# Three columns of one tile by single byte-addressed transfers, and transposes in TensorE's transpose mode

## The edit

A third field of tile 14 is taken out of GpSimd's list and gathered by single transfers: 288 from SyncE and 96 from ScalarE in place of 192 and 64. VectorE computes the byte address of each row ahead (row number times 33, then shifted left by 2), and each transfer takes a range of 132 bytes at that address, where before it took a row of the table by its number, copied to a fresh register. Register loads bring 32 addresses at a time and not 16. The transposes of direct pieces and of the last field use `transpose` in place of a matmul with the identity.

```diff
-    SINGLES = [(TILES - 2, 0), (TILES - 2, 1)]
-    BATCH = 16
+    SINGLE_TILE = TILES - 2
+    SINGLES = [(SINGLE_TILE, i) for i in range(3)]
+    BATCH = 32
...
+        row_bytes = rows_dram.rearrange("n r -> (n r)").unsqueeze(0).bitcast(U8)
+
         def fetch_singles(engine, start, stop):
             numbers = [engine.alloc_register(f"number{b}") for b in range(BATCH)]
             for j, (t, i) in enumerate(SINGLES):
                 engine.wait_ge(single_made[j], 16)
                 for first in range(start, stop, BATCH):
-                    engine.load(numbers, single_row[:, j * P + first:j * P + first + BATCH])
+                    engine.load(numbers, single_at[:, j * P + first:j * P + first + BATCH])
                     for b in range(BATCH):
-                        engine.dma_start(direct[first + b:first + b + 1, t, i, :],
-                                         rows_dram[bass.ds(engine.snap(numbers[b]), 1), :]).then_inc(single_landed[j], 16)
+                        byte = bass.RuntimeValue.of_register_unchecked(numbers[b], min_val=0, max_val=4 * F * V * ROW)
+                        engine.dma_start(direct[first + b:first + b + 1, t, i, :].bitcast(U8),
+                                         row_bytes[:, bass.ds(byte, 4 * ROW)]).then_inc(single_landed[j], 16)
...
-            sp.wait_ge(direct_made, 2)
-            for j, (t, i) in enumerate(SINGLES):
-                sp.dma_start(single_row[:, j * P:(j + 1) * P], direct_row[:, t, i:i + 1]).then_inc(single_made[j], 16)
+            sp.wait_ge(single_counted, 1)
+            for j in range(len(SINGLES)):
+                sp.dma_start(single_at[:, j * P:(j + 1) * P], single_byte[:, j:j + 1]).then_inc(single_made[j], 16)
...
             make_direct(slice(HT, TILES), idx[:, HT:TILES, S:F])
+            dve.wait_ge(direct_made, 2)
+            step(nc.vector.tensor_scalar(single_word[:], direct_row[:, SINGLE_TILE, 0:len(SINGLES)], float(ROW), None,
+                                         ALU.mult))
+            settle()
+            nc.vector.tensor_scalar(single_byte[:], single_word[:], 2, None, ALU.logical_shift_left
+                                    ).then_inc(single_counted, 1)
...
                     for j in range(tiles):
-                        last = nc.tensor.matmul(xt[k % 2][0:D_ROWS, j * P:(j + 1) * P], lhsT=direct_wide[:, t + j, :],
-                                                rhs=ident[:], start=True, stop=True)
+                        last = nc.tensor.transpose(xt[k % 2][0:D_ROWS, j * P:(j + 1) * P], direct_wide[:, t + j, :],
+                                                   ident[:])
                 elif kind == "field":
                     pe.wait_ge(last_field_squared, 1)
-                    last = nc.tensor.matmul(xt[k % 2][0:ROW + 1, 0:P], lhsT=last_field[:], rhs=ident[:],
-                                            start=True, stop=True)
+                    last = nc.tensor.transpose(xt[k % 2][0:ROW + 1, 0:P], last_field[:], ident[:])
```

More of the change, by code:

```diff
@@ L11 @@
 U32 = mybir.dt.uint32
+U8 = mybir.dt.uint8
 ALU = mybir.AluOpType
@@ L86, in deepfm_kernel @@
     LAST_LAND = slice(D1 - E, D1 + E + 1)
-    SINGLES = [(TILES - 2, 0), (TILES - 2, 1)]
-    BATCH = 16
+    SINGLE_TILE = TILES - 2
+    SINGLES = [(SINGLE_TILE, i) for i in range(3)]
+    assert (1 + F * V) * ROW < 1 << 24
+    BATCH = 32
     BY_ACT = 32
@@ L179, in deepfm_kernel @@
         direct_row = sb("direct_row", [P, TILES, DIRECT], U32)
-        single_row = sb("single_row", [1, len(SINGLES) * P], U32)
+        single_word = sb("single_word", [P, len(SINGLES)], U32)
+        single_byte = sb("single_byte", [P, len(SINGLES)], U32)
+        single_at = sb("single_at", [1, len(SINGLES) * P], U32)
         capped = sb("capped", [P, NH, S, HT])
@@ L314, in deepfm_kernel @@
         w1_field_loaded = sem("w1_field_loaded")
+        single_counted = sem("single_counted")
         single_made = [sem(f"single_made{j}") for j in range(len(SINGLES))]
```

## The program it belongs to

```python
e = fm_emb[f_ix, idx]                        # 2048 x 26 x 16
s = e.sum(axis=1)
fm_out = fm_bias + lin_w[f_ix, idx].sum(axis=1) \
       + 0.5 * ((s * s).sum(axis=-1) - (e * e).sum(axis=(1, 2)))
d = dnn_emb[f_ix, idx].reshape(B, F * E)     # 2048 x 416
h = relu(d @ W1 + b1)                        # 64
h = relu(h @ W2 + b2)                        # 32
dnn_out = (h @ W3 + b3)[:, 0]
return sigmoid((stack([fm_out, dnn_out], axis=1) @ Wf + bf)[:, 0])
```

## Baseline

| | |
|---|---|
| median of 3 runs | 147.47 us (147.47 to 148.53) |
| the profiled execution's own time | 147.96 us |
| its span in the profile | 146.1 us |
| busy: DVE, POOL, PE, ACT | 114.3, 104.1, 80.3, 33.9 us |
| indirect DMAs of POOL (L410) | 61 direct, 45 columns, 1 last field |
| share of the chain that ended last | POOL 58%, issue 20%, PE 15% |
| granted TensorE clock | full in all 40 slices |

### One profiled run, no edit

The page is one execution under the profiler, slowest core; times in us unless marked ns, Lnnn a source line. Parts: engine busy times, 40 slices in busy tenths (PEclk is TensorE's granted clock), DMA queues, the critical chain, the costliest instruction groups (busy, mean ns, idle before and its releaser), DMA issues.

```text
span 146.1 us, 2584 instructions
## 1 busy us (share of the span) xinstructions
PE 80.3 (55%) x454; PEld 56.1 (38%) x455; DVE 114.3 (78%) x421; ACT 33.9 (23%) x75; POOL 104.1 (71%) x121
## 2 busy tenths in 40 slices
PE   0010000003303030018999999999899979999792
PEld 0000000002202020016887666776667656766441
DVE  3699999999999998499666997989699759855231
ACT  3300000000000000003233535335443534334341
POOL 5877777777777777777777777777777777777600
PEclk9999999999999999999999999999999999999999
DMA  3233211111111111111111111111111111111000
GB/s 75 18 59 63 43 14 19 17 15 14 13 17 13 14 14 14 19 16 19 14 14 14 15 17 18 12 14 14 14 16 14 21 14 14 18 16 13 12 7 2
DMA packets 7745, 2.82 MB, mean 19 GB/s; under 512 B 5863, under 2 KB 7703, under 8 KB 7725
## 3 DMA queue, kind: packets, MB, share of 16 engines
q0 software_dynamic: 3424, 1.81, 11.4%
q10 hardware_dynamic: 2864, 0.44, 1.7%
q1 hardware_dynamic: 1437, 0.37, 1.4%
HBM read 2.60 MB, written 0.01 MB: 18 GB/s over the span
## 4 chain that ended last, share of the span: by engine, by line
POOL 58%; issue 20%; PE 15%; DMA 3%; ACT 1%; DVE 1%; DVEq 0%
POOL direct L410 36%; POOL pool L410 22%; PE xt L909 5%; PE sums L950 4%; DMA direct<-in_rows,direct_row 2%; PE end_bank L962 1%; DMA idx_first<-in_r_idx 1%; PE end_bank L970 1%; PE xt L897 1%; PE sums L934 1%; PE sums L920 1%; PE tables L976 1%; ACT h L1044 1%; ACT ends L1050 1%; PE sums L942 0%
## 5 line engine op out<-in xcount | busy, mean ns | idle before, releaser
L410 POOL DMA_INDIRECT direct<-in_rows,direct_row x61 | 58.7, 962 | 19.3 <-issue 18.3
L410 POOL DMA_INDIRECT pool<-in_rows,pool_row x45 | 42.5, 944 | 13.7 <-issue 13.7
L1039 ACT COPY x<-xt 114x512 f32<-114x512 f32 (+3 forms) x37 | 19.2, 519 | 47.2 <-PE xt L897 26.4
L909 PE MATMUL xt<-to_sample,pool 128*114 128x256 f32 x106 | 28.4, 389 | 0.1
L950 PE MATMUL sums<-x,w_win 114*82 114x256 f32 x106 | 27.3, 378 | 0.0
L782 DVE TENSOR_SCALAR to_sample<-tables,sample 128x256 f32<-128x256 f32 x53 | 25.1, 474 | 0.0
L909 PEld LDWEIGHTS xt<-to_sample,pool 128*114 128x114 f32 x106 | 17.6, 177 | 6.9 <-issue 3.1
L950 PEld LDWEIGHTS sums<-x,w_win 114*82 114x82 f32 x106 | 15.8, 151 | 5.8
L780 DVE TENSOR_SCALAR tables<-tables,got_field 128x6 f32<-128x6 f32 x53 | 11.8, 223 | 5.1 <-issue 2.6
L897 PE MATMUL xt<-ident,direct_wide 128*114 128x128 f32 x32 | 6.9, 346 | 15.7 <-DVE direct_wide L819 13.8
L631 DVE TENSOR_TENSOR to_slot<-slot_i,tables 128x3072 bf16<-128x3072 uint32 x4 | 13.4, 3343 | 0.0
(11 more groups left out here) (148 smaller groups left out, 116.5 us busy)
## 6 DMA issues: line engine op xcount, KB each, us to landing
direct<-in_rows SPq DMA_DIRECT2D x192, 0.1 KB
direct<-in_rows ACTq DMA_DIRECT2D x64, 0.1 KB
direct<-in_rows,direct_row POOLq DMA_INDIRECT x61, 2.4
pool<-in_rows,pool_row POOLq DMA_INDIRECT x45, 2.4
w_win<-in_W ACTq DMA_DIRECT2D x17, 24.0 KB
idx<-in_r_idx SPq DMA_DIRECT2D x1, 208.0 KB, 3.3
w_rows<-in_W SPq DMA_DIRECT2D x1, 88.0 KB
single_row<-direct_row SPq DMA_DIRECT2D x2, 0.5 KB
```

The source lines that it names most:

```text
L410: nc.gpsimd.indirect_dma_start(out=rows, out_offset=None, in_=rows_dram, in_offset=bass.IndirectOffsetOnAxis(ap=numbers, axis=0)).then_inc ...
L909: last = nc.tensor.matmul(xt[k % 2][0:X_ROWS, j * SPAN:(j + 1) * SPAN], lhsT=pool[:, v, TURN], rhs=to_sample[:, m % AHEAD, j, :], start=Tr ...
L1039: nc.scalar.copy(x[k % 2][0:rows, 0:width], xt[k % 2][0:rows, 0:width]).then_inc(x_kept, 1)
```

## Forecast, written ahead of the run

GpSimd's indirect DMAs were taken to pace most of the kernel, and a TensorE and ScalarE chain the tail from about 119 us. Transpose savings of 0.25, 0.15, 0.15 and 0.1 gave 147.47 - 0.65 = 146.8 us, range 145.7 to 148.6.

## On the chip

Slower: a run takes 1.6% more time than it did.

The change took the kernel to 150.35 us (median of 4 runs, 149.71 to 150.97) against 148.0 us before (4 runs, 147.47 to 148.64); the ratio is 1.0161, 95% interval [1.0114, 1.0209]: slower, where 146.8 us were forecast. The profiled execution took 149.71 us, its span is 146.7 us against 146.1.

A forecast was written before the change was run, and what follows sets the result against it.

The forecast's parts named there:

- the sum: Whole kernel: 147.47 - 0.65 = 146.8 us, from transpose savings of about 0.25, 0.15, 0.15 and 0.1 us.
- the tail: From about 119 us on: a chain of TensorE and ScalarE, so most of GpSimd's saved 1.25 us becomes slack.
- The transposes' sizes: Three chain transposes of 0.66, 0.45, 0.43 us give back about 0.25, 0.15, 0.15; last field's about 0.1; first perhaps partly lost.
- the 0.4 forecast for its three transposes: In the tail: savings of about 0.15 and 0.15 us on the chain and 0.1 for the last field's transpose.
- The 0.65 us forecast for the whole: Whole kernel: the total saving taken off 147.47 us, all from transposes.
- The third column of transfers: Tile 14's third field leaves GpSimd's list: only its last five DMAs move up 1.25 us, no longer setting the end.
- the work on the address: SyncE's 0.43 us per transfer, 0.225 of it issue: much of the rest goes, leaving 0.30 us each.
- the forecast 118: SyncE's queue: 288 transfers at 0.30 us and nine loads of up to 2.4 us end near 118 us.
- the forecast deadline of 136 us: Tile 14's single transfers must be in by about 136 us; ScalarE's copy of it starts at 136.49.
- The danger named: SyncE's queue: address work stays, 0.43 us per transfer, ends at 145 us, kernel about 155; slower by over 1%: chance 0.15.

## Looking back

### Why the prediction was wrong

**The main cause.** The change made TensorE faster in a stretch where it then had to wait for GpSimd's DMAs. The transposes in transpose mode brought it 1.45 us earlier to the wait for tiles 12 and 13, whose rows came 0.30 us later than before; it stood idle there for 2.67 us where it had stood 0.92, and the granted clock fell from 2.4 to 1.2 GHz for about 3.4 us just as the tail, where TensorE sets the time, began. With the transposes alone the kernel took 151.02 us, with the single transfers alone 147.98, and with the whole change and eight idle-filling matmuls ahead of that wait 147.60. Taking about 2 us of other matmuls out of the kernel before, without any of the change, made it slower in the same way: 150.46 us against 148.89.

**The step that failed** is the sum. It said that the tail is a chain of TensorE and ScalarE from 119 us on, which is right for the kernel before, and that the transposes on it give back 0.25, 0.15, 0.15 and 0.1 us, which treats every row as one at full clock. It asked whether time saved at 119 us would be lost to slack, but not what happens to the time that twelve earlier transposes save between 65 and 118 us. That time had no way to reach the end; it piled up as idle time before the wait that GpSimd's DMAs set, and the sum put the price of that at nothing. From its first transpose at 65 us to the start of its last group ahead of this wait TensorE takes 52.68 and 52.35 us in the two kernels with all their work and matmul transposes, and 51.24, 50.62 and 50.88 in the three with the transpose mode. In the profiles the fall costs 1.71 + 1.20 us for two groups of work that take 0.86 us each at full clock. The other three runs of the change have longer spans than the profiled one: 147.7 to 148.4 us at mean clocks of 0.963 to 0.977, against 146.7 at 0.988. From 2 x (1 - 0.97) x 147.7 one can estimate some 9 us at the low level in such a run, where the profile has 3.4; where the rest lies no trace here shows.

**Not all of the loss is the clock's.** Three of the four runs of the change took 2.9 to 3.2 us more than their span and one 1.7, while the 19 runs of the kernel before took 1.7 to 1.9 us more. If its four runs that go with the result did so too, their median span is about 146.2 us (an estimate) against 147.75, so that some 1.5 of the 2.35 us lost lie in the span, where the clock acts, and the rest outside it, which nothing here explains. In the kernels with the transposes alone and with less work the loss stands in the spans: three of the four runs of each took only 1.7 to 2.0 us more than their spans, and these are 148.2 to 149.9 us, where the runs of the kernel before with a mean clock of 0.99 or more have 145.6 to 147.2.

**The transposes' sizes**, forecast as savings of 0.25, 0.15 and 0.15 us and 0.1 for the last field, were about right. On the chain the second and third went from 0.45 to 0.30 and from 0.43 to 0.28 us. The last field's row went from 0.34 (its share of the chain with matmul transposes) to 0.11, but the matmuls right behind it take longer: from its start to ScalarE's next instruction it is 1.00 us for 1.16. The first went, at full clock, from 0.66 to 0.40, and this was lost altogether: with the hole filled the chain runs through a column's DMA until 125.3 us. The Trainium skill ("TensorE: Matmul & The Clock Gate", section "Terms") lists the transpose mode as four times faster for float32; what these rows show is one instruction for two, and two thirds of the time on a chain of dependent work. In a dense stretch at full clock the next group starts 0.22 us after two of them (70.15 to 70.37), for 0.44 with matmuls (71.86 to 72.30), which is half and not a quarter.

**What the change gives with the clock kept** is read from the profiles of two kernels: the whole change with the filler (147.60 us) and the change with matmul transposes (147.98 us). From the column's unit at about 126 us to the last sigmoid the one takes 143.83 - 126.42 = 17.41 us, the other 143.84 - 125.96 = 17.88, so the tail is 0.47 us shorter, near the 0.4 forecast for its three transposes. The 0.65 us forecast for the whole were never there to see, since the 0.25 of the first transpose was absorbed.

**The third column of transfers**, which was expected to bring almost nothing since only DMAs with slack stand behind it, was judged rightly: the kernel with it alone can't be told from the kernel before, 0.9965 [0.991, 1.002]. Of the work on the address less went than forecast: the fused register operation of 44 ns is gone, the move of 29 ns stays, and a transfer takes (124.3 - 12.8 - 8 x 2.12) / 287 = 0.33 us on SyncE, for 0.43 before and 0.30 forecast; a load of 32 registers takes 2.12 us for 1.23 of 16. SyncE ends at 124.5 us, not at the forecast 118, and the forecast deadline of 136 us holds.

**The danger named** was the wrong one. It was looked for in SyncE's queue, which might have come too late with its transfers, while the slowdown came from the part of the change that only removes work. A rule that was not weighed is that of the Trainium skill ("TensorE: Matmul & The Clock Gate", section "Why this matters for your kernels"): it asks to avoid idle gaps of TensorE between bursts of matmuls if the throughput is not to drop. The traces agree in kind, though the clock fell here behind gaps somewhat shorter than the rule warns of: in the profiles, idle stretches of 0.92 to 1.33 us at this place show no fall behind them, those of 2.43 to 2.71 us one each. The Trainium skill also says (same page, "Part 4: PE-mode transpose") that the transpose mode isn't counted as activity in the way of matmuls. That isn't needed for the fall, as the clock fell around plain matmul transposes as well, once there was less work before them.

**Open.** The kernel before had a mean clock below 0.99 in 9 of 19 runs, though the idle stretch of its profile is only 0.92 us; whether the stretch was longer in those runs no trace shows. Its own gain from a filler was not tried, and neither was a filler elsewhere, so what part of the 147.60 us is owed to helping an old weakness and not only to undoing the new one isn't settled.

### What to carry to other kernels

When work comes off an engine that isn't the bottleneck, look for the next wait on that engine that another one sets: the saving gathers there as idle time. On TensorE such a stretch can be worse than the work that it replaces, because the clock can be at half rate when the late input arrives, so work out the new length of the idle stretch and look at the granted clock behind it. If the hole can't be closed by reordering, a few matmuls that nothing reads close it (here eight, 1.9 us of TensorE, took the time from 150.35 to 147.60 us).

### What the runs showed of the hardware

- The fall of the clock isn't tied to one moment of the idle stretch. In the profile of the change it was down by 119.5 us, before work came back at 119.76; in the kernel with less work the clock was still at 1.00 from 119.5 to 120.25 us and 0.51 from there to 122.5 us, although TensorE was already busy again from 119.42 on.
- TensorE can be at the low rate while the clock rows read full. In the kernel before, behind an idle stretch of 12.89 us, the same group of four matmuls of 128 columns takes 1.06 us and then 0.60, with PEclk at 1.00 in both. Where PEclk reads 0.50, in the kernel with the transposes alone at 123.50 us, it takes 1.04.

```profile
65.25 1.17 PE L897 MATMUL xt<-ident,direct_wide 128*114 128x128 f32 x4 [12.89 <-DVE direct_wide L819]
...
68.93 1.06 PE L920 MATMUL sums<-ident,left_wide 128*82 128x128 f32 x4
...
71.42 0.60 PE L920 MATMUL sums<-ident,left_wide 128*82 128x128 f32 x4
```

- GpSimd's third indirect DMA, at 6.2 us, took 1.81 us before, 2.16 with the change and with the filled hole, 1.63 with the single transfers alone, 1.41 with the transposes alone and 1.76 with less work, against 0.94 for nearly all others. Every later DMA moves with it: in all six profiles VectorE's last sum over the rows of tiles 12 and 13 starts 110.5 to 110.7 us after the fourth DMA does. So a moment late in one profile lies some tenths from the same moment in another, whatever the kernel.
- A microsecond can lie outside the span: the filled kernel's profiled execution took 148.88 us with a span of 146.1, another of its runs 147.52 with 145.8. So the spans are compared too before a step of a microsecond is put down to the kernel's work.
